# Source degrees looked up for all four columns of a chunk, and edge lists loaded straight from the input

**Trace summary.** How to read it: one execution, slowest core, us unless ns; L and a number is a source line. 1 busy time by engine, 2 the same in 40 slices (tenths; PEclk the granted TensorE clock), 3 DMA queues, 4 the chain that set the end, 5 groups by cost and what they waited for, 6 DMA issues and landing times. The chain is left out here.

```text
span 1509.6 us, 24308 instructions
## 1 busy us (share of the span) xinstructions
PE 1039.8 (69%) x6555; PEld 636.6 (42%) x6555; DVE 1160.7 (77%) x3800; ACT 864.0 (57%) x1784; POOL 1123.6 (74%) x1097
## 2 busy tenths in 40 slices
PE   0894577777773000788888875777756999999960
PEld 0221244444442000677777774344433555555530
DVE  1999799999999885599999999355553777777750
ACT  0694566666662110578888886566543666666630
POOL 1587777777777777777777777777777777777775
PEclk9997899999996555799999998999987999999985
DMA  6102355565557774322223231244334332322200
GB/s 157 28 20 33 95 177 191 192 191 184 183 178 248 262 238 137 108 56 54 62 71 74 71 73 42 78 136 136 106 95 99 80 79 75 76 75 75 72 19 7
DMA packets 120652, 163.53 MB, mean 108 GB/s; under 512 B 58886, under 2 KB 76301, under 8 KB 120449
## 3 DMA queue, kind: packets, MB, share of 16 engines
q10 hardware_dynamic: 32639, 99.12, 19.2%
q1 hardware_dynamic: 53398, 33.26, 9.7%
q0 software_dynamic: 34496, 29.76, 8.8%
HBM read 90.41 MB, written 77.51 MB: 111 GB/s over the span
## 5 line engine op out<-in xcount | busy, mean ns | idle before, releaser
L1426 POOL DMA_INDIRECT x_all<-in_x_dram,idx x392 | 428.1, 1092 | 164.3 <-issue 119.2
L1467 POOL DMA_INDIRECT out_dram<-x_all,idx x196 | 202.7, 1034 | 59.7 <-issue 57.9
L1458 POOL DMA_INDIRECT x_all<-x1t,idx x196 | 199.3, 1017 | 62.3 <-issue 52.4
L1446 POOL DMA_INDIRECT x1t<-x_all,idx x196 | 196.7, 1003 | 59.7 <-issue 56.1
L773 PE MATMUL ps<-xT,wx_d 64*96 64x512 f32 x392 | 136.3, 629 | 42.6 <-ACT cT L545 26.7
L805 PE MATMUL ps<-zT,sq 128*128 128x196 f16 x1200 | 113.2, 255 | 52.1 <-DVE zT L1249 27.4
L805 PEld LDWEIGHTS ps<-zT,sq 128*128 128x128 f16 x1200 | 106.4, 100 | 59.5 <-issue 52.4
L750 PE MATMUL ps<-ident,x_in 128*128 128x128 f32 x392 | 53.9, 282 | 99.9 <-ACT zT L556 38.9
L805 PE MATMUL ps<-zT,outb 128*128 128x196 f16 x1152 | 103.3, 248 | 25.8 <-DVE zT L1249 25.4
L1436 POOL DMA_INDIRECT d_all<-dinv_t,idx x98 | 92.9, 948 | 29.9 <-issue 26.2
L551 ACT ACTIVATE sq<-x_in 128x1024 f32<-128x1024 f32 x49 | 51.5, 1050 | 110.2 <-DVE x_in L1118 110.2
(11 more groups left out here) (187 smaller groups left out, 2642.0 us busy)
## 6 DMA issues: line engine op xcount, KB each, us to landing
x_in<-in_x_dram ACTq DMA_DIRECT2D x48, 512.0 KB, 4.0
x1t<-x_in ACTq DMA_DIRECT2D x48, 512.0 KB, 4.6
out_dram<-outb ACTq DMA_DIRECT2D x48, 512.0 KB
x_in<-next_t SPq DMA_DIRECT2D x49, 256.0 KB
x1m<-x_in ACTq DMA_DIRECT2D x17, 512.0 KB, 4.2
x_in<-x1m ACTq DMA_DIRECT2D x17, 512.0 KB, 3.6
x_all<-in_x_dram,idx POOLq DMA_INDIRECT x392
cT<-look_t SPq DMA_DIRECT2D x49, 128.0 KB
```

What stands on the lines that cost most here:

```text
L1426: pool.indirect_dma_start(x_e[:, c, t, h, :], None, x, at(c, h * TPC + t)).then_inc(g_x[c % 4], 16)
L1446: pool.indirect_dma_start(x1t, at(c, 2 * TPC + t), x_e[:, c, t, 1, :], None, bounds_check=N - 1, oob_is_err=False).then_inc(q_sc[c % 4], 16)
L1458: pool.indirect_dma_start(x_e[:, k, t, 0, :], None, x1t, at(k, t)).then_inc(r_ga[n % 4], 16)
L1467: pool.indirect_dma_start(out, at(k, 3 * TPC + t), x_e[:, k, t, 0, :], None, bounds_check=N - 1, oob_is_err=False).then_inc(r_sc[n % 4], 16)
```

**Old kernel.**

| | before |
|---|---|
| median of three runs | 1514.4 us |
| the profiled execution: its own time, its span | 1511.23 us, 1509.6 us |
| busy: PE, DVE, ACT, POOL | 1039.8, 1160.7, 864.0, 1123.6 us |
| first gather of rows on GpSimd | starts at 50.09 us |
| sums pass, picks of target columns (196) | first starts at 632.9, last at 935.6 us |
| stretch 800 to 900 us: DVE, ACT, PE, POOL busy | 97.07, 83.16, 80.03, 76.64 us |
| last DVE instruction of the messages pass | starts at 1461.50 us |

**Computes.**

```python
# N = 100000 nodes, D = 64; E = 25000 edges, sorted by dst; edge_attr has 32 columns
deg  = ones(N).at[src].add(1)
dinv = rsqrt(deg)
w    = dinv[src] * dinv[dst]
y    = segment_sum(w[:, None] * x[src], dst) + (dinv * dinv)[:, None] * x
x1   = layernorm(x + y)
h        = gelu(concat(x1[src], x1[dst], edge_attr) @ W_m1 + b_m1)
messages = gelu(h @ W_m2 + b_m2)
boxes    = segment_sum(messages, dst)
c        = gelu(concat(x1, boxes) @ W_c1 + b_c1)
out      = layernorm(x1 + x1 + gelu(c @ W_c2 + b_c2))
```

**Patch.** The edge windows, the sources for the histogram and the sources for the columns are loaded straight from the input, where before a copy in DRAM, written in single words, came first (that copy is kept, written in rows of 125, for lists that are not sorted). All columns and indices are computed before the histogram begins, where before they came after its first eight tiles. The reciprocal square root of all degrees, its table in DRAM and the gathers of single words from it are gone; the epsilon of the dense pass is computed from the degrees with one reciprocal, as EPS*(1 - 1/(deg+1))^2. All four source columns of a chunk are looked up. The lookups of a chunk become two units, its targets and the sources of four chunks on, each of two PSUM banks out of three pairs; a unit is written when the unit three places before it has been picked out. In the dense pass the second layer writes to banks 2 and 3 instead of 0 and 1.

```diff
@@ -34,11 +34,10 @@
-LS = 2
+LS = 4
...
-EARLY = 2
...
@@ -220,10 +216,11 @@
+        ps_o2 = ps[:, 2:4, :]
...
-        look_bank = lambda s, t: (5, 6, 4, 7, 2, 1)[3 * s + t // 2]
-        ps_look = [[ps[:, look_bank(s, t), (t % 2) * LC:(t % 2 + 1) * LC] for t in range(TPC + LS)] for s in range(2)]
+        look_banks = ((5, 6), (4, 7), (2, 1))
+        ps_look = [[ps[:, pair[t // 2], (t % 2) * LC:(t % 2 + 1) * LC] for t in range(TPC)] for pair in look_banks]
...
@@ -370,6 +363,16 @@
+        def units(c):
+
+            return max(c.n + 1, 0) + min(c.n + AHEAD + 1, CH)
+
+        def look_units(c):
+
+            first = units(c.back(1)) if c.n > -AHEAD else 0
+            targets, sources = (c.n, lcol, range(TPC)), (c.n + AHEAD, scol, range(TPC, TPC + LS))
+            return list(enumerate([unit for unit in (targets, sources) if 0 <= unit[0] < CH], first))
+
...
@@ -382,32 +385,27 @@
-            sp.dma_start(dsts[1:E + 1, :], dst.rearrange("(n a) -> n a", a=1)).then_inc(s_dst, 16)
+            edge = RE * (ROWS - 1)
+            sp.dma_start(rwin[1:ROWS - 2, :], bass.AP(dst.tensor, RE - 1, [[RE, ROWS - 3], [1, RE + 2]])).then_inc(s_win, 16)
+            sp.wait_ge(s_edge, 3)
+            sp.dma_start(rwin[ROWS - 2:ROWS - 1, :],
+                         dst[edge - RE - 1:edge + 1].rearrange("(q e) -> q e", q=1)).then_inc(s_win, 16)
+            sp.dma_start(rwin[ROWS - 1:ROWS, 0:E - edge + 1],
+                         dst[edge - 1:E].rearrange("(q e) -> q e", q=1)).then_inc(s_win, 16)
+            sp.dma_start(rwin[0:1, 1:RE + 2], dst[0:RE + 1].rearrange("(q e) -> q e", q=1)).then_inc(s_win, 16)
+
...
+            rows_of = lambda a: a.rearrange("(a b) c -> a (b c)", a=200)
+            flat = lambda a: a.rearrange("(a b) -> a b", a=200)
+            sp.dma_start(rows_of(dsts[1:E + 1, :]), flat(dst)).then_inc(s_dst, 16)
...
-
-            full = E // RE
-            sp.wait_ge(s_hfill, 1)
-            sp.dma_start(rsrc[0:full, :], src[0:full * RE].rearrange("(q e) -> q e", e=RE)).then_inc(s_hsrc, 16)
-            sp.dma_start(rsrc[full:full + 1, 0:E - full * RE],
-                         src[full * RE:E].rearrange("(q e) -> q e", q=1)).then_inc(s_hsrc, 16)
-
-            sp.wait_ge(s_dst, 64)
-            window = bass.AP(dsts.tensor, 0, [[RE, ROWS], [1, RE + 2]])
-            sp.dma_start(rwin, window).then_inc(s_win, 16)
-
...
-            sp.dma_start(srcs[0:E, :], src.rearrange("(n a) -> n a", a=1)).then_inc(s_copy, 16)
+            sp.dma_start(rows_of(srcs[0:E, :]), flat(src)).then_inc(s_copy, 16)
...
-            sp.wait_ge(s_sorted, 1)
-            sp.wait_ge(s_ucount, 1)
-            sp.wait_ge(s_copy, 32)
...
-            sp.dma_start(rwin, window).then_inc(s_rows, 16)
-            sp.dma_start(rsorted, srcs.rearrange("(q e) a -> q (e a)", e=RE)).then_inc(s_rows, 16)
...
@@ -473,6 +473,15 @@
+            full = E // RE
+            act.wait_ge(s_hfill, 1)
+            act.dma_start(rsrc[0:full, :], src[0:full * RE].rearrange("(q e) -> q e", e=RE)).then_inc(s_hsrc, 16)
+            act.dma_start(rsrc[full:full + 1, 0:E - full * RE],
+                          src[full * RE:E].rearrange("(q e) -> q e", q=1)).then_inc(s_hsrc, 16)
+            act.wait_ge(s_edge, 4)
+            act.dma_start(rsorted[0:full, :], src[0:full * RE].rearrange("(q e) -> q e", e=RE)).then_inc(s_rows, 16)
+            act.dma_start(rsorted[full:full + 1, 0:E - full * RE],
+                          src[full * RE:E].rearrange("(q e) -> q e", q=1)).then_inc(s_rows, 16)
...
@@ -501,11 +510,6 @@
-            act.activation(zT[:, 1, 0:CH * J], deg[:, :], ACT.Sqrt).then_inc(s_root, 1)
-            act.wait_ge(s_dinv, 1)
-            act.dma_start(dinv_t.rearrange("(c p j) a -> p c (j a)", p=P, j=J),
-                          dinv[:, :].rearrange("p (c j) -> p c j", j=J)).then_inc(s_dt, 16)
-
...
@@ -744,7 +742,7 @@
-                    pe.wait_ge(d_og, n.n)
+                    pe.wait_ge(d_Ts, 2 * n.n)
...
@@ -768,15 +766,17 @@
                     pe.wait_ge(d_Ts, 2 * n.n + i + 1)
-                    if q >= 2 or n.n >= 1:
+                    if q >= 2:
                         pe.wait_ge(d_cg, 4 * n.n + q - 1)
+                    elif n.n >= 1:
+                        pe.wait_ge(d_og, n.n)
                     pe.matmul(ps[0:HC, 2 + half, :], wx_d[half * D:(half + 1) * D, :],
...
                     i, half = divmod(q, 2)
-                    pe.wait_ge(d_cg, 4 * n.n + q + 1)
-                    mm = pe.matmul(ps[half * D:(half + 1) * D, i, :], wc2[0:HC, :],
+                    pe.wait_ge(d_cg, 4 * n.n + i + 3)
+                    mm = pe.matmul(ps_o2[half * D:(half + 1) * D, i, :], wc2[0:HC, :],
                                    cT[0:HC, half * FREE + i * 512:half * FREE + (i + 1) * 512],
...
@@ -797,12 +797,12 @@
-            def look(b, tiles):
-
-                for t in tiles:
+            def look(b, unit, tiles):
+
+                for i, t in enumerate(tiles):
                     for g in range(LQ):
                         for a in range(2):
-                            mm = pe.matmul(ps_look[b.slot][t], l_hot[b.slot][:, g, t * P:(t + 1) * P], steps[:, g, a, :],
+                            mm = pe.matmul(ps_look[unit % 3][i], l_hot[b.slot][:, g, t * P:(t + 1) * P], steps[:, g, a, :],
                                            start=g == 0 and a == 0, stop=g == LQ - 1 and a == 1)
...
@@ -817,9 +817,10 @@
                     pe.wait_ge(q_hot, b.n + AHEAD + 1)
-                    if b.n + AHEAD >= 2:
-                        pe.wait_ge(q_sel, b.n + AHEAD - 1)
-                    look(b, range(0 if b.real() else TPC, TPC + LS if b.back(-AHEAD).real() else TPC)).then_inc(q_look, 1)
+                    for unit, (_, _, tiles) in look_units(b):
+                        if unit >= 3:
+                            pe.wait_ge(q_sel, unit - 2)
+                        look(b, unit, tiles).then_inc(q_look, 1)
                 if d.real():
...
@@ -935,11 +930,16 @@
-            dve.memset(mask[:, :, :], 0.0).then_inc(s_zeros, 1)
+            last = slice(ROWS - 2, ROWS)
+            dve.memset(rwin[last, 0:RE + 1], OFF).then_inc(s_edge, 1)
+            dve.memset(rwin[last, RE + 1:RE + 2], 2 * OFF).then_inc(s_edge, 1)
+            dve.memset(rwin[0:1, 0:1], -1).then_inc(s_edge, 1)
+            dve.memset(rsrc, OFF).then_inc(s_hfill, 1)
+            dve.memset(rsorted[last, :], 0).then_inc(s_edge, 1)
...
-            dve.memset(rsrc, OFF).then_inc(s_hfill, 1)
+            dve.memset(mask[:, :, :], 0.0).then_inc(s_zeros, 1)
...
@@ -1006,19 +1007,13 @@
-            for slot in range(4):
-                onehots(0, slot, False)
-            with dve.Fori(1, EARLY) as turn:
-                for slot in range(4):
-                    onehots(turn, slot, True)
-
-
+            dve.wait_ge(s_sorted, 1)
...
+            then(dve.tensor_tensor(rows[:, 4, :], here, prev, ALU.is_equal), s_ri, 1)
+            then(dve.tensor_tensor(rows[:, 5, :], here, nxt, ALU.is_equal), s_ri, 2)
...
-            then(dve.tensor_tensor(rows[:, 4, :], here, prev, ALU.is_equal), s_ri, 1)
-            then(dve.tensor_tensor(rows[:, 5, :], here, nxt, ALU.is_equal), s_ri, 2)
...
@@ -1056,24 +1051,22 @@
-            with dve.Fori(EARLY, TILES // 4) as turn:
+            for slot in range(4):
+                onehots(0, slot, False)
+            with dve.Fori(1, TILES // 4) as turn:
...
-            root = zT[:, 1, 0:CH * J]
...
-            dve.tensor_scalar(deg[:, :].rearrange("p (a b) -> p a b", a=2), hist, 1.0, None, ALU.add).then_inc(s_deg, 1)
-            dve.wait_ge(s_root, 1)
-            then(dve.reciprocal(dinv[:, :], root), s_deg, 2)
-            newton(dinv[:, :], deg[:, :], root, s_deg, 2)
-            dve.sem_inc(s_dinv, 1)
-
...
-            then(dve.tensor_tensor(a1, dinv[:, :], dinv[:, :], ALU.mult), s_scale, 1)
-            then(dve.tensor_scalar(a1, a1, 1.0, None, ALU.add), s_scale, 2)
-            then(dve.tensor_tensor(a1, a1, a1, ALU.mult), s_scale, 3)
-            then(dve.reciprocal(r1, a1), s_scale, 4)
-            then(dve.tensor_scalar(eps_a[:, :], r1, EPS, None, ALU.mult), s_scale, 5)
+            by_bank = lambda a: a.rearrange("p (a b) -> p a b", a=2)
+            dve.wait_ge(s_same, 64)
+            dve.tensor_scalar(by_bank(a1), hist, 2.0, None, ALU.add).then_inc(s_scale, 1)
+            dve.tensor_scalar(by_bank(deg[:, :]), hist, 1.0, None, ALU.add).then_inc(s_deg, 1)
+            dve.wait_ge(s_scale, 1)
+            then(dve.reciprocal(r1, a1), s_scale, 2)
+            then(dve.tensor_scalar(a1, r1, -1.0, 1.0, ALU.mult, ALU.add), s_scale, 3)
+            then(dve.scalar_tensor_tensor(eps_a[:, :], a1, EPS, a1, ALU.mult, ALU.mult), s_scale, 4)
...
@@ -1145,7 +1138,7 @@
-            ew = 2 * TPC + LS
+            ew = 3 * TPC
...
@@ -1193,18 +1186,15 @@
                 if -AHEAD <= d.n < CH:
-                    dve.wait_ge(q_sel, d.n + AHEAD + 1)
+                    dve.wait_ge(q_sel, units(d))
                 if c.real():
```

(94 more changed lines are left out.)

**Predicted.** GpSimd, its queue late, would come to wait for the sums pass, ending at 946 - 36 + 85 = 995 us; the last scatter at 1000 us instead of 973 us moves the end +27 us: 1535 us, range 1500 to 1555 us.

**Effect.** The kernel now needs 4.1% more time.

The changed kernel takes 1575.51 us (median of four runs, 1573.77 to 1576.97) against 1514.72 us before (median of four runs, 1510.19 to 1515.09): ratio 1.0408, 95% interval 1.0385 to 1.0431. The profiled execution has a span of 1574.9 us, 65.3 us more than the 1509.6 us before.

The account below looks back on a forecast made before the run.

Parts of the forecast that it names:

- GpSimd's queue is late: Around the sums pass: last scatter 27 us after the pass's last chunk; removing 98 word gathers, some 126 us, makes GpSimd wait.
- The period of the sums pass rises from 6.3 to 8.1 us: Sums pass: each chunk takes about 8.1 us instead of 6.3 us, 1.8 us more.
- two more picks: VectorE in each sums pass chunk: two more picks add 0.68 us, a dropped copy gives 0.1 us back.
- a stall of 1.2 us: Sums pass: VectorE waits about 1.2 us per chunk for sums transposed behind the sources' lookup on TensorE.
- 83 us and a few more: Sums pass: 1.8 us more over some 46 chunks makes 83 us, and a few more for the first four.
- The pass begins 36 us earlier: Sums pass: begins 36 us earlier, 26 us from the first edge list work and about 10 us from dropped arithmetic.
- The first work on the edge lists moves from 32 to 6 us: Start-up: work waiting until 31.95 us for the copied list starts near 6 us from the input, 26 us sooner.
- the second reciprocal and its steps give 10 us: Before the sums pass: dropping a 5.05 us reciprocal, three Newton steps and a square root saves about 10 us.
- The last scatter comes 5 us after the pass: End of the sums pass: last scatter of x1 5 us after the pass, at 1000 us instead of 973 us.
- the end 536 us after that: After the last scatter of x1: GpSimd issues indirect transfers without a pause, and the kernel ends 536 us later.
- The messages pass: Late in the kernel: ends 48 us before the end, has some 15 us to spare and does not set it.
- The way to the other side: Sums pass: TensorE hides the new wait, period 7.0 us, pass ends near 942 us, kernel about 1486 us; faster had 0.18.

**Why the prediction was wrong.**

The main cause of the outcome is a wait in the sums pass. The two new lookup units share three pairs of PSUM banks, so TensorE may look up the sources only after VectorE has picked the previous chunk's targets, and the transposes that VectorE needs next stood behind that lookup in TensorE's order. This closed a round of 8.17 us for each chunk, against 6.3 us before. With only the transposes moved ahead of the lookup, and the same work in each chunk, the period was 7.03 us and the kernel took 1522.4 us instead of 1575.5 us, 53 us less, where the whole change had cost 61 us. This cause the prediction had. The second cause, which it had not, is the dense pass's new banks: with the second layer back in its old banks the kernel took 15.7 us less. With both undone the kernel took 1506.6 us, 0.4% less than before.

Point by point:

- **GpSimd's queue is late and the gathers' removal only lets it wait for the pass.** Right. Without the 98 gathers of single words, a constant standing in for what they fetched, the kernel before took 1494.5 us instead of 1513.5 us, and its sums pass ended at 946.8 us as before (946.6 us). Of the 122.8 us that these gathers had held GpSimd (the prediction put 126 us) some 19 us were to be had.
- **The period of the sums pass rises from 6.3 to 8.1 us, by two more picks and a stall of 1.2 us.** Right: 8.17 us, with VectorE waiting ahead of the accumulation of sums, 1.04 us in one chunk and 55.1 us in 41 waits from 640 to 980 us, 1.3 us in the mean. From the end of the dense pass to the end of the sums pass the time grew by 82.1 us, where 83 us and a few more were forecast, and that it came so near is in part luck: only 41 chunks came at the full pace, not 46, and gave 75 us (8.23 against 6.41 us in the mean), while 8 us more went by before the first write of x1. With the order on TensorE changed so that this wait is gone, the pass was still 31.7 us longer than before, 0.7 us in each chunk at 7.03 us; that much is the added work, with a short wait ahead of the scan (10.5 us in all).
- **The pass begins 36 us earlier.** Here the prediction failed. It took the gain at the start-up as the gain at the start of the sums pass, and said nothing of what the new banks do to the dense pass in between. The dense pass began only 25.7 us earlier (149.6 to 123.9 us) and took 17.4 us longer, so that it ended a mere 8.3 us earlier (582.8 to 574.5 us). With the second layer of the dense pass put back into its old banks the pass took 436.5 us instead of 450.6 us, so 14.1 of the 17.4 us are the banks (the other 3.3 us stay open); the granted clock in 260 to 360 us was 1.00 instead of 0.86, and the kernel took 1559.9 us. The Trainium skill describes a like pattern in another kernel (TensorE: Matmul & The Clock Gate, section "A second HAM failure mode: psum-queue depth-cycling"): TensorE cycles through banks, idles shortly and often between groups of matmuls, and its clock swings between its two levels. This trace agrees as to the clock, 0.86 against 1.00, but not as to the idling: the gaps in a chunk at full clock add up to 1.77 us with the new banks and 2.16 us with the old ones.
- **The first work on the edge lists moves from 32 to 6 us, and the second reciprocal and its steps give 10 us.** Both are right as far as they go: the targets' windows were in use at 5.51 us, and from VectorE's first read of the histogram to the dense pass's first reduce it took 123.89 - 114.60 = 9.3 us instead of 149.56 - 130.36 = 19.2 us. What was missed are the sources: their two loads let VectorE work on only at 11.95 and 20.93 us, after waits of 5.55 and 5.21 us. These 10.8 us are what the start-up fell short of the 36 us (25.7 us): between the first work on the lists and the first read of the histogram VectorE was busy 93.6 us in both traces, in 98.4 us before and 109.1 us after.
- **The last scatter comes 5 us after the pass, the end 536 us after that.** Both were more. The last scatter started 12.1 us after the last write of x1, because the last chunks, without sources to look up, come 2.2 to 4.1 us apart, while their four scatters take 5.2 us; it was 12.1 us too in the kernel before without its word gathers. And the end came 542.4 us after the last scatter. The 536 us of the prediction were counted from a scatter at 972.44 us that was not the last; from the last, at 975.54 us, they are 534.1 us. With the old dense banks the value was 536.2 us, so 6 of the 8 us belong to the banks too; GpSimd fills this part with transfers, no more than 0.3 us apart once they begin, and among them the gathers of x1 took 1046 ns in the mean, 1025 ns with the old banks and 1017 ns before. The messages pass did not set the end, as forecast.

- **The way to the other side: TensorE hides the wait, the period is 7.0 us and the kernel takes 1486 us.** It did not hide it. When the order was changed so that it does, the period was 7.03 us, but the kernel took 1522.4 us, since the sum for this case used the same 36 us, 5 us to the last scatter and 536 us behind it; with the old dense banks besides it took 1506.6 us.

Together: by its own sum the prediction has the trace end at 1000 + 536 = 1536 us, and it ended at 1574.9 us. Of these 38.9 us, 25.4 us are the end of the pass (1020.4 us and not 995 us), which started 27.7 us later than forecast and grew by 3 us less; 7.1 us are the last scatter behind it, and 6.4 us what follows. The direction and the mechanism named for it were right. The step that failed is the 36 us: one edit of the diff, the banks of the dense pass, was described and never costed (15.7 us of the kernel's time), and nothing was put down for the loads of the sources, for which VectorE waited 10.8 us. The banks alone do not explain the miss, as with them undone the kernel still took 1559.9 us, above the 1555 us at the top of the range.

For the loads of the sources the Trainium skill has a rule that bears on them (DMA: Bandwidth & Descriptors, section "Why a DMA increments its semaphore by 16 and not by 1"): a transfer is spread over the largest number of DMA engines up to 16 that divides the outer dimension of both its sides. By that rule the 97 rows of the sources, a prime number, would go to one engine, and the 95 rows of the target windows to five. The trace agrees in order, 4.6 us from issue to use for the 95 rows against 10.2 and 18.0 us for the two loads of 97. But each of these times also covers loads of one row that were issued behind the long one, the second load of 97 was issued behind the first on ScalarE's queue, and no run here shows which engines carried them.

**What to carry to other kernels.**

When buffers are rotated among more users than before, write down for one period which instruction waits for which, engine by engine and in each engine's own order: a lookup put ahead of four short transposes cost 53 us here, and putting them first again took no added work. Taking work from the busiest queue is worth only its lag behind whatever it will wait for next (19 of 123 us here). And cost every edit of a diff, the ones beside the point too: the change of two banks in another pass cost 15.7 us here.

**What the runs showed of the hardware.**

Here a dense pass with less idle time on TensorE lost its clock, and one with more kept it. With the second layer in banks 2 and 3 the gaps between TensorE's groups in a chunk at full clock are 0.86, 0.36 and 0.55 us, with the old banks 0.86 and 1.30 us; yet from 260 to 360 us the granted clock was 0.86 in the mean in the first case and 1.00 in the second. The slowest chunks then took 11.9 us instead of 9.6 us, though VectorE, not TensorE, is the busiest engine of that pass with the old banks (97.6% busy). Nor do the new banks lose the clock everywhere: in the rest of the dense pass, behind the sums pass, it was 1.00 with them from 1080 to 1130 us, and the chunks came 8.5 us apart instead of the 9.6 us with the old banks. No run shows what tells the two stretches apart.
